# A fused cross-attention and FFN kernel: the context chunks of the opening laid between the pieces of batch 0's attention

### What does this kernel compute?

```python
x = x + xattn(layernorm(x), ctx)        # x (16, 512, 512), ctx (16, 77, 512)
x = x + ffn(layernorm(x))
# xattn: enc = layernorm(x), dec = ctx
Sim = enc @ w1 + (dec @ w2) + einsum(enc * w3, dec) + b_sim     # (16, 512, 77)
A = softmax(Sim, axis=2);  hq_hat = A @ dec
Batt = softmax(max(Sim, axis=2), axis=1);  hc_bar = Batt @ enc  # broadcast over the rows
hcq = concat([enc, hq_hat, enc * hq_hat, enc * hc_bar]) @ W_qv + b_qv
# ffn: 512 -> 2048 -> 512
h = x @ W1 + b1
q = h + (cos(th) * wr + sin(th) * wi) * 0.1 * wi * sin(th + 0.1 * h)
y = relu(q) @ W2 + b2
```

### What does the change do?

The context rows are now 10 chunks of 126 (the last of 98), and each engine has a fixed order of work in which the chunks stand between the pieces of batch 0's attention. Rows, turned chunks and products have four buffers each where they had two. G is stored with each chunk's rows whole (504 floats for a partition, in place of four pieces of 112); batches later load it in parts. All of G is formed on ScalarE, where VectorE had half. v is no longer formed for each chunk and stored: each batch reduces its own 77 rows. The products of chunks 6 to 9 are copied out of PSUM by ScalarE and get their bias on VectorE in the first steps of the FFN. The low parts of weights and context that GpSimd formed are formed on VectorE. The variance for batch 0 comes from one aggregation instruction on VectorE. Loads of constants and of x are cut in pieces with semaphores of their own.

```diff
-    CR = 112
-    CN = B * J // CR
+    CR = 126
+    CN = -(-B * J // CR)
     JA = P - J
     JB = 2 * J - JA
-    LATE = 4
+    GAP = 6
...
-    g_dram = nc.dram_tensor("g_dram", [P, C, B * J], F32).ap()
+    g_dram = nc.dram_tensor("g_dram", [CN, P, C, CR], F32).ap()
     hqw_dram = nc.dram_tensor("hqw_dram", [B * J, D], F32).ap()
-    v_dram = nc.dram_tensor("v_dram", [B * J, 1], F32).ap()
...
-        c_rows = [h2[0:CR, q] for q in range(2)]
-        c_turned = [act[:, 2 * q, :, 0:C * CR] for q in range(2)]
-        c_gfull = [ph[:, q, 0:C * CR] for q in range(2)]
-        c_product = [X[0:CR, 1, q] for q in range(2)]
+        def chunk_rows(k):
+            return min(CR, B * J - k * CR)
+
+        def chunk_of_row(r):
+            return r // CR
+
+        def g_parts(n):
+
+            first, last = n * J, n * J + J
+            parts = []
+            while first < last:
+                k = chunk_of_row(first)
+                end = min(last, (k + 1) * CR)
+                parts.append((k, first - k * CR, end - first, first - n * J))
+                first = end
+            return parts
+
+        def ctx_loads(n):
+
+            return 0 if n == 0 else len(g_parts(n)) + 6
+
+        def ctx_count(n):
+
+            return 16 * sum(ctx_loads(m) for m in range(n + 1))
+
+        def g_slot(k):
+            return 0 if k == 0 else 1 + k % 2
+
+        def g_stores(slot, k):
+
+            return 16 * sum(1 for m in range(k) if g_slot(m) == slot)
+
+        c_rows = [h2[:, 0], h2[:, 1], ph[:, 0], ph[:, 1]]
+        c_turned = [act[:, q, :, 0:C * CR] for q in range(4)]
+        c_gfull = [kk[:, 0:C * CR], xin[:, 0, 0:C * CR], xin[:, 1, 0:C * CR]]
+        c_product = [X[:, 1, q] for q in range(4)]
...
+            def g_out(k):
+                sp.wait_ge(c_g, C * (k + 1))
+                sp.dma_start(g_dram[k].rearrange("p c j -> p (c j)"), c_gfull[g_slot(k)]
+                             ).then_inc(g_stored[g_slot(k)], 16)
+
+            def product_out(k):
+                sp.wait_ge(c_out, k + 1)
+                sp.dma_start(hqw_dram[bass.ds(k * CR, chunk_rows(k)), :], c_product[k % 4][0:chunk_rows(k)]
+                             ).then_inc(p_stored[k % 4], 16)
...
+                g_out(0)
+                rows_in(4)
+                sp.dma_start(w0_sb[:], wqv_dram[0]).then_inc(s_w0, 16)
+                sp.wait_ge(s_w1q_lo, C)
+                sp.dma_start(w3_sb[:], wqv_dram[3]).then_inc(s_w3, 16)
+                g_out(1)
+                rows_in(5)
+                product_out(0)
+                sp.dma_start(b2_bc[:], row(b2, P)).then_inc(s_b2, 16)
+                g_out(2)
+                rows_in(6)
+                sp.wait_ge(p_stored[0], 16)
+                stack_load(0, hqw_raw, hqw_tail, hqw_dram, hqw0_in)
+                product_out(1)
+                xin_load(1)
+                for k in range(3, CN):
+                    g_out(k)
+                    if k + 4 < CN:
+                        rows_in(k + 4)
+                    if k < 5:
+                        product_out(k - 1)
+                product_out(4)
+                product_out(5)
+                for c in range(2, C):
+                    first_tile_load(c)
...
+            def multiply(k):
+
+                m = chunk_rows(k)
+                pe.wait_ge(c_tlo, k + 1)
+                if k == 0:
+                    pe.wait_ge(s_w1q_lo, C)
+                if k == 1:
+                    pe.wait_ge(cols_done, 1)
+                if k >= 2:
+                    if k - 2 < GAP:
+                        pe.wait_ge(c_out, k - 1)
+                    else:
+                        pe.wait_ge(c_copy, k - 1 - GAP)
                 for c in range(C):
-                    hq = c_turned[q][:, :, c * CR:(c + 1) * CR]
+                    hq = c_turned[k % 4][:, :, c * CR:c * CR + m]
                     w = w1q[:, :, c]
-                    three(hid[0:CR, q], hq[:, 0], hq[:, 1], w[:, 0], w[:, 1], c == 0, c == C - 1,
+                    three(hid[0:m, k % 2], hq[:, 0], hq[:, 1], w[:, 0], w[:, 1], c == 0, c == C - 1,
                           c_mm if c == C - 1 else None)
...
+                pe.wait_ge(s_ident, 1)
+                turn(0)
+                turn_vectors()
+                turn(1)
+                multiply(0)
+                tr_first(0, 0)
+                tr_first(0, 1)
+                turn(2)
+                multiply(1)
+                tr_first(0, 2)
+                tr_first(0, 3)
+                turn(3)
+                multiply(2)
                 sim(0, 0)
-                single_step(turn_and_multiply, CN - 2)
+                turn(4)
+                turn(5)
                 sim_rows(0)
+                multiply(3)
                 spread_max(0)
-                single_step(turn_and_multiply, CN - 1)
+                multiply(4)
+                turn(6)
+                turn(7)
                 prob_turn(0)
+                multiply(5)
+                turn(8)
+                turn(9)
                 hq_hat(0, 0)
-                pe.wait_ge(c_gd, 2 * CN)
-                pe.wait_ge(c_out, CN)
+                pe.wait_ge(c_tlo, CN)
                 products(0, 0, True)
-                for t in range(RT):
-                    tr_second(0, t)
+                multiply(6)
+                multiply(7)
+                tr_second(0, 0)
+                tr_second(0, 1)
+                multiply(8)
+                tr_second(0, 2)
+                tr_second(0, 3)
+                multiply(9)
...
+            def high_parts(k):
+
+                sc.wait_ge(c_tr, k + 1)
+                need(sc, c_mm, k - 3)
+                nc.scalar.copy(c_turned[k % 4][:, 0], acc[:, k % 4, 0:C * CR]).then_inc(c_thi, 1)
+                sc.wait_ge(cols_done, 1)
+                need(sc, g_stored[g_slot(k)], g_stores(g_slot(k), k))
+                for c in range(C):
+                    cs = slice(c * CR, (c + 1) * CR)
+                    nc.scalar.activation(c_gfull[g_slot(k)][:, cs], acc[:, k % 4, cs], ACT.Identity,
+                                         bias=w1c[:, c:c + 1], scale=w3c[:, c:c + 1]).then_inc(c_g, 1)
+
+            def product_copy(k):
+                m = chunk_rows(k)
+                sc.wait_ge(c_mm, k + 1)
+                sc.wait_ge(p_stored[k % 4], 16 * (k // 4))
+                nc.scalar.copy(c_product[k % 4][0:m], hid[0:m, k % 2]).then_inc(c_copy, 1)
...
-            def low_parts(s, i, q):
-
-                ve.wait_ge(c_raw[q], 16 * i + 16)
-                need(ve, c_vr, s)
-                ve.tensor_tensor_reduce(out=kk[0:CR], in0=c_rows[q], in1=e_bc[0:CR], scale=1.0, scalar=0.0,
-                                        op0=ALU.mult, op1=ALU.add, accum_out=vraw[0:CR, q:q + 1]
-                                        ).then_inc(c_vr, 1)
-                ve.wait_ge(c_ga, 2 * (s + 1))
-                low(c_turned[q][:, 1], acc[:, q, 0:C * CR], c_turned[q][:, 0]).then_inc(c_tlo, 1)
-                need(ve, c_stored[q], 32 * i)
-                ve.wait_ge(c_vr, s + 1)
-                ve.tensor_tensor(vsum[0:CR, q:q + 1], vraw[0:CR, q:q + 1], bsim[0:CR], ALU.add).then_inc(c_v, 1)
-                for c in range(2, C):
-                    ve.tensor_scalar(c_gfull[q][:, c * CR:(c + 1) * CR], acc[:, q, c * CR:(c + 1) * CR],
-                                     w3c[:, c:c + 1], w1c[:, c:c + 1], ALU.mult, ALU.add).then_inc(c_gd, 1)
-                if not (isinstance(s, int) and s == 0):
-                    product_add(s - 1, i + q - 1, 1 - q)
...
+            def low_part(k):
+                ve.wait_ge(c_g, C * (k + 1))
+                low(c_turned[k % 4][:, 1], acc[:, k % 4, 0:C * CR], c_turned[k % 4][:, 0]).then_inc(c_tlo, 1)
+
+            def product_add(k):
+
+                m = chunk_rows(k)
+                if k == 0:
+                    ve.wait_ge(s_bqv, 16)
+                if k < GAP:
+                    ve.wait_ge(c_mm, k + 1)
+                    need(ve, p_stored[k % 4], 16 * (k // 4))
+                    source = hid[0:m, k % 2]
+                else:
+                    ve.wait_ge(c_copy, k - GAP + 1)
+                    source = c_product[k % 4][0:m]
+                ve.tensor_tensor(c_product[k % 4][0:m], source, bqv_bc[0:m], ALU.add).then_inc(c_out, 1)
+
+            def first_tile_low(c):
+                ve.wait_ge(w_hi, c + 1)
+                low(ws[:, c, 1], w_raw[:, c % 2], ws[:, c, 0]).then_inc(w_lo, 1)
+
+            def w1_low(f):
+                ve.wait_ge(w1_hi, f + 1)
+                low(w1s[:, f % NW1, 1], w1_raw[:, f % 2], w1s[:, f % NW1, 0]).then_inc(w1_lo, 1)
+
+            def tile_low(p):
+                ve.wait_ge(w_hi, count_of(0, p) + 1)
+                low(ws[:, slot_of(p), 1], w_raw[:, p % 2], ws[:, slot_of(p), 0]).then_inc(w_lo, 1)
+
+            def context_low(n):
+                ve.wait_ge(ctx_hi, 4 * (n + 1))
+                for raw, dst in ((hq_raw, hqs), (hqw_raw, hqw)):
```

(229 more changed lines are left out.)

223 lines of the change are left out of this document (77 added, 146 removed).

### Where does the old version spend its time?

How to read it: one execution, slowest core, us unless ns; L and a number is a source line. 1 busy time by engine, 2 the same in 40 slices (tenths; PEclk the granted TensorE clock), 3 DMA queues, 4 the chain that set the end, 5 groups by cost and what they waited for, 6 DMA issues and landing times.

```text
span 2105.7 us, 25378 instructions
## 1 busy us (share of the span) xinstructions
PE 2007.0 (95%) x9073; PEld 1643.6 (78%) x9073; DVE 1342.8 (64%) x2332; ACT 954.5 (45%) x1642; POOL 479.5 (23%) x888
## 2 busy tenths in 40 slices
PE   4668799999999999999999999999999999999999
PEld 3456577888888888888888888888888888888887
DVE  4365666667675766757676666767666675766654
ACT  2215345354453636354353635545363645536343
POOL 2013342121222212122221212122121212222111
PEclk8778899999999999999999999999999999999999
DMA  8924568565665756476675747576575646666463
GB/s 145 126 86 155 187 231 256 143 224 150 197 210 164 239 155 224 130 212 193 183 233 152 229 135 226 160 206 210 161 235 147 226 133 207 204 176 216 133 210 127
DMA packets 147658, 386.33 MB, mean 183 GB/s; under 512 B 29192, under 2 KB 37456, under 8 KB 147536
## 3 DMA queue, kind: packets, MB, share of 16 engines
q0 software_dynamic: 77184, 281.05, 44.1%
q1 hardware_dynamic: 70352, 103.68, 17.5%
HBM read 343.98 MB, written 40.70 MB: 183 GB/s over the span
## 4 chain that ended last, share of the span: by engine, by line
PE 85%; DMA 7%; DVE 2%; POOL 2%; issue 1%; ACT 1%; SPq 1%; DVEq 0%; ACTq 0%; POOLq 0%
PE acc L502 15%; PE acc L503 15%; PE acc L504 15%; PE hid L504 10%; PE hid L502 10%; PE hid L503 10%; DMA w_raw<-in_L_ffn_W 2%; PE mis L599 2%; DMA g_dram<-ph 2%; DMA ctx_raw<-hqw_dram 1%; POOL ws L1398 1%; PE mis L510 1%; PE mis L511 1%; PE acc L510 1%; PE acc L511 1%
## 5 line engine op out<-in xcount | busy, mean ns | idle before, releaser
L502 PE MATMUL hid<-T,w1s 128*128 128x512 f32 x1024 | 406.1, 397 | 13.5 <-POOL w1s L1328 7.4
L502 PE MATMUL acc<-ws,act 128*128 128x512 f32 x1024 | 405.0, 395 | 0.1
L504 PE MATMUL hid<-T,w1s 128*128 128x512 f32 x1024 | 401.4, 392 | 0.0
L503 PE MATMUL hid<-T,w1s 128*128 128x512 f32 x1024 | 400.8, 391 | 0.0
L503 PE MATMUL acc<-ws,act 128*128 128x512 f32 x1024 | 400.3, 391 | 0.0
L504 PE MATMUL acc<-ws,act 128*128 128x512 f32 x1024 | 400.2, 391 | 0.0
L827 ACT ACTIVATE ph<-hid,hbias 128x512 f32<-128x512 f32 x256 | 176.1, 688 | 429.1 <-PE hid L504 429.1
L836 ACT ACTIVATE act<-h 128x512 fp32r<-128x512 f32 x256 | 161.8, 632 | 358.3 <-DVE h L1058 336.1
L1072 DVE SCALAR_TENSOR_TENSOR act<-h,act 128x512 fp32r<-128x512 f32 x256 | 183.8, 718 | 205.1 <-ACT act L836 205.1
L1066 DVE TENSOR_SCALAR kk<-ph 128x512 f32<-128x512 f32 x256 | 110.7, 432 | 310.5 <-ACT ph L827 310.5
L1341 POOL DMA_DIRECT2D ws<-w2x_dram x240 | 127.0, 529 | 695.6 <-PE acc L504 678.0
(11 more groups left out here) (153 smaller groups left out, 2831.3 us busy)
## 6 DMA issues: line engine op xcount, KB each, us to landing
w1s<-w1x_dram POOLq DMA_DIRECT2D x240, 512.0 KB, 4.5
ws<-w2x_dram POOLq DMA_DIRECT2D x240, 512.0 KB, 4.5
ws<-wqx_dram POOLq DMA_DIRECT2D x56, 512.0 KB, 4.5
X<-in_x SPq DMA_DIRECT2D x16, 1024.0 KB, 9.4
xin<-in_x SPq DMA_DIRECT2D x15, 1024.0 KB, 6.6
out_x<-X SPq DMA_DIRECT2D x15, 1024.0 KB, 4.4
w_raw<-in_L_ffn_W SPq DMA_DIRECT2D x32, 256.0 KB, 4.2
w1x_dram<-w1s SPq DMA_DIRECT2D x16, 512.0 KB, 4.6
```

The lines of the kernel that those rows point to most:

```text
L502: pe.matmul(dst, w_hi, m_hi, start=start, stop=False)
L503: pe.matmul(dst, w_hi, m_lo, start=False, stop=False)
L504: mm = pe.matmul(dst, w_lo, m_hi, start=False, stop=stop)
```

### How fast was the old version?

| | |
|---|---|
| time, median of 3 runs | 2109.46 us (2106.01 to 2122.72) |
| profiled execution | 2107.84 us, span 2105.7 us |
| TensorE busy | 2007.0 us (95%), mean granted clock 0.976 |
| VectorE / ScalarE / GpSimd busy | 1342.8 (64%) / 954.5 (45%) / 479.5 us (23%) |
| DMA | 147658 packets, 386.33 MB, mean 183 GB/s |

### Did it help?

Faster: a run takes 2.4% less time than it did.

The kernel after takes 2061.57 us (median of 4 runs, 2060.27 to 2065.42); the kernel before, run beside it, 2114.07 us. The ratio is 0.9763, 95% interval 0.974 to 0.9786. The profiled execution has a span of 2063.6 us, 42.1 less than before. The traces therefore account for 42 of the 52.5 us between the medians: the single executions of the kernel before spread from 2106 to 2123 us, and its profiled one (2107.84 us) is a short one, while that of the kernel after (2065.42 us) is its longest.

What follows compares the result with a forecast made beforehand. It took TensorE to bound steady batches, and G's small-packet stores and the waits for them to hold the opening; 2109.5 - 42 (opening) - 2 (batch 0) gave about 2065 us, range 2045 to 2090.

Steps and rivals of the forecast that it cites:

- That the DMA engines and the waits for G's stores held the opening: First 155 us: DMA over 100% busy at 97 to 116 GB/s; ScalarE waits 30.0 us for G stores, VectorE 31.0 for ScalarE.
- That they did so because G was stored in pieces of 448 bytes: Opening: cutting G's packets from 512 to 128 a chunk, each four times as long and more, removes these waits.
- That TensorE's gaps in batch 0's attention would be filled by chunks: Opening, 100 to 125 us, TensorE 8.7 us busy of 25: four multiply steps behind batch 0's attention fill most of it.
- That the opening would take 110 to 115 us: Start of kernel: TensorE's 91.7 us, somewhat less, plus about 15 us and handovers, in place of 155; gain about 42 us.
- That VectorE's work would stay near 74 us: Opening: VectorE loses each chunk's v reduction and takes GpSimd's low parts, so its sum stays near 74 us.
- That batch 0 would gain 2 us: First batch's own loop, 170 us paced by splitting weights: VectorE's faster low part, behind its other work, gains 2 us.
- That later batches would not move: Batches after the first, where TensorE is busy for all of 120 us: no change in time expected.

### Why the forecast of 2065 us came true although three of its steps were wrong

The main cause of the gain is the end of the 4-byte stores of v: v has one value for each context row, and the kernel before stored it for each of the 11 chunks of 112 rows, one element from each partition, just ahead of the chunk's G. With v formed but not stored (each batch reads b_sim in its place), and nothing else changed, the kernel before starts its FFN at 119.9 us in place of 156.7 and takes 2074.4 us against 2109.9 beside it; with such stores put into the kernel after, the FFN starts at 126.5 us in place of 101.4 and the time goes from 2061.6 to 2091.6 us.

- **That the DMA engines and the waits for G's stores held the opening** was right. ScalarE's waits fell from 30.0 to 7.3 us and VectorE's behind it from 31.0 to 13.8.
- **That they did so because G was stored in pieces of 448 bytes** was wrong, and this was the step that named the mechanism. G put back into pieces of 504 bytes in the kernel after: 2064.4 us, FFN from 102.0 us. G in whole rows in the kernel before: 2105.3 us against 2113.5, FFN from 153.2 us. The removal of v entered the forecast only as VectorE's time. But its store, 112 elements of 4 bytes for a chunk, made transfers of all kinds slow: there were 188 packets over 1.5 us (of 2048 bytes up to 6.1, where the median is 84 ns) in the first 110 us, and 1 without the stores; and G stores, product stores and row loads that landed in 10 to 12 us and not in 2.7 to 2.8. With two buffers for each, that was the pace of the chunks. The Trainium skill, page "DMA: Bandwidth & Descriptors", section "Specifications", gives 512 bytes as the least transfer for full rate and says that below it an engine reads, modifies and writes. The runs agree only in part with this as a threshold: pieces of 448 and 504 bytes are below it as well and cost at most 3.5 us at the start of the FFN, where the 4-byte elements cost 25 to 37 us. No run shows what an engine does inside such a store.
- **That TensorE's gaps in batch 0's attention would be filled by chunks** was right in kind and small: with the order of before put back into the kernel after, the FFN starts 5.9 us later, and the median is 12 us higher (2073.6 us).
- **That the opening would take 110 to 115 us** was a term sized too high: it took 101.4. The sum kept TensorE's 91.7 us, less an amount that it did not name for one chunk less and a better clock, and added 15 us and handovers; TensorE was busy for 74.9 us at a granted clock of 0.92, and idle for 26.5. Most of the difference goes with the clock: in the kernel before with v not stored, 350 recorded matmuls, as many as before, took 79.4 us at 0.90 in place of 91.9 at 0.79.
- **That VectorE's work would stay near 74 us** was sized too high as well, without an effect on the sum: up to the FFN it was busy for 61.7 us.
- **That batch 0 would gain 2 us** was wrong: it lost 5.7. TensorE waits in batch 0 for W1's low parts on GpSimd in the kernel before, and on VectorE in the kernel after:

```profile
PE hid L502 <- POOL w1s L1328: 7.4, 3, 3.7
...
PE hid L539 <- DVE w1s L1062: 12.0, 4, 6.7
```

That is 4.6 us more, and matches most of the loss. That moving W1's low parts made it is not shown, since they were not put back alone. With only the context's low parts back on GpSimd batch 0 took 183.6 us in place of 187.2, and that wait was 8.2 us; but three other kernels with all low parts on VectorE lie between 185.3 and 189.0 us.
- **That later batches would not move** was wrong: they lost 0.60 us each, 7.9 in 13. The forecast gave no reason for it, and did not look at what the low parts, new on VectorE, would stand ahead of. The chain that ended last (start, length) shows it in one such batch of the kernel after:

```profile
803.99 0.68 DVE hqs L1062
804.67 0.60 DVE hqw L1062
...
809.05 0.61 DVE at_s L1228
...
809.70 0.50 PE mis L547
```

The two low parts of the context (hqs and hqw) stand ahead of the cast (at_s) that TensorE waits for. The matmul behind that cast starts 0.67 us after the one before it, in place of 0.24 us, and the next one 0.34 us later in place of 0.23: 0.54 of the 0.60 us of a batch (timelines of the kernel after, then of the one with the low parts on GpSimd):

```profile
809.03 0.39 PE L541 MATMUL hid<-T,w1s 128*128 128x512 f32 x1
809.70 0.50 PE L547 MATMUL mis<-at_s,hqs 128*128 128x512 f32 x1 [0.29 <-DVE at_s L1228]
...
804.07 0.40 PE L541 MATMUL hid<-T,w1s 128*128 128x512 f32 x1
804.31 0.39 PE L547 MATMUL mis<-at_s,hqs 128*128 128x512 f32 x1
```

With them back on GpSimd a batch takes 120.79 us, as before the change (120.77), and the kernel 2055.0 us.

The sum came out by luck, because the errors cancelled: 42 us were forecast for the opening and 55.3 came, and 13 us were lost behind it where a gain of 2 was forecast. The kernel before, too, took 2114.07 us beside the kernel after, and the sum had started from 2109.5. What stays open: of the 55.3 us, 36.8 come with the v stores alone and 5.9 go with the order alone; how the rest divides among four buffers, one chunk less, G on one engine and the smaller loads was not separated. The v stores cost 36.8 us in the kernel before and 25.1 in the kernel after, so what they cost hangs on the rest of the kernel. Nor was it tried whether it is the size of 4 bytes or the adjacency of the elements in DRAM that makes the stores so costly.

### What carries over to other kernels?

When DMA engines are busy nearly all the time while they move little, look at the smallest packets first, however few bytes they carry: here a store of one 4-byte element from each partition slowed the transfers behind it, and forming the value again where it is used cost 0.9 us of VectorE a batch and none of the batch's time (120.79 against 120.77 us). Before an operation is moved to an engine with idle time, look in the chain at what it will stand ahead of on that engine. And put each named cause back alone: here the total fitted a wrong cause within 4 us.

### What did the runs show of the hardware?

- Eleven stores of 448 bytes, each in 112 elements of 4 bytes, cost 36.8 us of a 156.7 us opening (left out alone), and ten of at most 504 bytes 25.1 us (added alone to the kernel after); single packets of 2048 bytes took up to 6.1 us with them, where the median is 84 ns.
- Pieces of 448 or 504 bytes in place of rows of 1792 or 2016 cost no more than 3.5 us at the start of the FFN (156.7 against 153.2, and 102.0 against 101.4).
- GpSimd took 1.28 us for a low part of 77 x 512 and VectorE 0.68 us; the slower engine was the better place in the later batches (120.79 us a batch against 121.37), since on VectorE the cast that TensorE waits for stood behind it.
